# First tile of a three-stage layer on 8 cores: constants on SyncE's queue, eight row buffers, loads in order of use, and row statistics one subtile later

## The edit

- The constants (with the two gain vectors and the bias) are issued by SyncE into its own queue. The controller weights leave the group of constants and are loaded last, behind Wo; they are first read in stage B.
- The first eight subtiles of x get eight separate buffers: XP, and buffers that stage A doesn't use for something else until later. Their loads wait for nothing.
- GpSimd issues x rows and weight blocks in one order: x 0 to 3, block 0 of Wg, Wq, Wk, the first half of Wv, x 4 and 5, the second half of Wv, block 1, x 6 and 7, blocks 2 and 3, Wo, controller.
- ScalarE does the sums of squares of four subtiles ahead of slot 0 instead of six, and then one in a slot for subtile s+5 instead of s+6. VectorE scales subtile s+4 in slot s, ahead of the second mask, where it scaled subtile s+5 behind the second half of the residual sum. GpSimd's `xpload` and `rinv` go behind its products in each slot.

Left out of the diff: the semaphore list, the renaming of the semaphores of the Wq and Wk blocks into one for each pair, and the wait for Wo that now also counts the controller.

```diff
...
@@ -185,13 +185,27 @@
         "d_yr d_yr7 d_xu0 d_xu1 d_xv0 d_xv1 d_rx d_f10 d_f11 d_f20 d_f21 d_f22 d_f23 d_ou0 d_ou1 "
         "g_P p_sel v_sel s_sel p_f1 g_ms g_bh g_bd p_f2 v_ib s_ib d_pm d_px0 d_px1 d_px2 v_inn g_px p_sct v_oz v_cst v_cag g_c1 g_c2 g_crs s_out"
     ).split()}
-    NCONST = len(CN) + 4
+    NCONST = len(CN) + 3
 
     def xwbuf(n):
         return XN[n % 2][:, :] if n in (NS - 4, NS - 3) else XP[n % 2][:, :] if n in (NS - 2, NS - 1) else XW[n % 2]
 
     def xwsem(n):
         return ("d_xv0", "d_xv1", "d_xu0", "d_xu1")[n - NS + 4] if n >= NS - 4 else "d_xw%d" % (n % 2)
+
+    def xwcount(n):
+        return 32 if n >= NS - 4 else 16 * (n // 2 + 2)
+
+    def xbuf(n):
+        if n < 8:
+            return (XP[0][:, :], XP[1][:, :], XW[0], XW[1], X2[0], X2[1], XS[0], XS[1])[n]
+        return XP[n % 2][:, :]
+
+    def xsem(n):
+        return ("d_xp0", "d_xp1", "d_xw0", "d_xw1", "d_xu0", "d_xu1", "d_xv0", "d_xv1")[n] if n < 8 else "d_xp%d" % (n % 2)
+
+    def xcount(n):
+        return 16 if n < 8 else 16 * (n // 2 - 2)
 
     def hs(h):
         return slice(h * 64, (h + 1) * 64)
...
@@ -245,7 +259,7 @@
 
             def wout(bank, half):
                 if w == 0 and half == 0:
-                    e.wait_ge(S["d_wo"], 16)
+                    e.wait_ge(S["d_wo"], 32)
                 e.wait_ge(S["s_o"], 2 * w + 2)
                 for kc in range(NKC):
                     i = e.matmul(bank[:, :], OT[w % 2][:, kc, :], WO[:, kc, half * 512:(half + 1) * 512],
...
@@ -628,7 +642,7 @@
             e.wait_ge(S["g_r"], n + 1)
             if n >= 2:
                 e.wait_ge(S["p_x"], n - 1)
-            e.tensor_scalar(XN[n % 2][:, :], XP[n % 2][:, :], ST[:, n:n + 1], 32.0,
+            e.tensor_scalar(XN[n % 2][:, :], xbuf(n), ST[:, n:n + 1], 32.0,
                             ALU.mult, ALU.mult).then_inc(S["v_xn"], 1)
 
         def hevict(n):
@@ -640,10 +654,14 @@
 
         e.memset(RR[:, :, 0:1], 0).then_inc(S["v_r0"], 1)
         e.wait_ge(S["v_r0"], 1)
-        for n in range(4):
-            xnorm(n)
-            hevict(n)
-        xnorm(4)
+        xnorm(0)
+        xnorm(1)
+        hevict(0)
+        xnorm(2)
+        hevict(1)
+        xnorm(3)
+        hevict(2)
+        hevict(3)
 
         for s in range(NSLOT):
             t, j = s // 4, s % 4
...
@@ -778,6 +796,8 @@
                 scan(2 * s + 1)
                 dqk(2 * s)
                 sqq(2 * s + 1)
+            if s + 4 < NS:
+                xnorm(s + 4)
             if gl:
                 amask(1)
                 state(1, 0)
@@ -788,8 +808,6 @@
                 hevict(s + 4)
             if wo:
                 x2half(1)
-            if s + 5 < NS:
-                xnorm(s + 5)
             if pj:
                 dqk(2 * s + 1)
 
@@ -964,17 +982,17 @@
 
     def scalar_A(e):
         P0, P1, PSS, PTR, PS0, PS1, PO, PU = PK
-        e.wait_ge(S["d_const"], 16 * NCONST)
 
         def xsq(n):
-            e.wait_ge(S["d_xp%d" % (n % 2)], 16 * (n // 2 + 1))
+            e.wait_ge(S[xsem(n)], xcount(n))
             if n >= 2:
                 e.wait_ge(S["p_x"], n - 1)
-            e.activation(XN[n % 2][:, :], XP[n % 2][:, :], AF.Square,
+            e.activation(XN[n % 2][:, :], xbuf(n), AF.Square,
                          accum_out=ST[:, n:n + 1]).then_inc(S["s_ss"], 1)
 
-        for n in range(6):
+        for n in range(4):
             xsq(n)
+        e.wait_ge(S["d_const"], 16 * NCONST)
 
         for s in range(NSLOT):
             t, j = s // 4, s % 4
@@ -1061,6 +1079,8 @@
                 kcopy(2 * s + 1)
                 expqk(2 * s)
                 vcopy(0)
+                if s == 0:
+                    xsq(4)
                 lnq(2 * s + 1)
                 lnk(2 * s + 1)
             if gl:
@@ -1068,8 +1088,8 @@
             if pj:
                 vcopy(1)
                 expqk(2 * s + 1)
-            if s + 6 < NS:
-                xsq(s + 6)
+            if s + 5 < NS:
+                xsq(s + 5)
 
     def scalar_B(e):
         join_A(e)
@@ -1141,11 +1161,8 @@
 
 
     def gpsimd_A(e):
-        for k in CN:
-            e.dma_start(out=CN[k][:, :], in_=dC[k]).then_inc(S["d_const"], 16)
-
         def xpload(n):
-            e.dma_start(out=XP[n % 2][:, :], in_=dxt[n * 128:(n + 1) * 128, :]).then_inc(S["d_xp%d" % (n % 2)], 16)
+            e.dma_start(out=xbuf(n), in_=dxt[n * 128:(n + 1) * 128, :]).then_inc(S[xsem(n)], 16)
 
         def xwload(n):
             if n >= NS - 4:
@@ -1164,40 +1181,28 @@
             e.wait_ge(S["g_ra"], n + 1)
             e.tensor_tensor(ST[:, n:n + 1], ST[:, n:n + 1], CN["cols"][:, 1:2], ALU.pow).then_inc(S["g_r"], 1)
 
-        xpload(0)
-        xpload(1)
-        e.dma_start(out=GA[:, :], in_=dW["ga"].rearrange("(c p) -> p c", p=128),
-                    allow_slow_non_contiguous=True).then_inc(S["d_const"], 16)
-        e.dma_start(out=GF[:, :], in_=dW["gf"].rearrange("(c p) -> p c", p=128),
-                    allow_slow_non_contiguous=True).then_inc(S["d_const"], 16)
-        e.dma_start(out=FBC[:, :], in_=dW["fb"].rearrange("e s f -> (e s) f")
-                    .rearrange("(j two) f -> (two f) j", two=2),
-                    allow_slow_non_contiguous=True).then_inc(S["d_const"], 16)
-        e.dma_start(out=CTL[:, :, :], in_=dW["ctl"].rearrange("(c p) e s -> p c (e s)", p=128)
-                    ).then_inc(S["d_const"], 16)
+        for n in range(4):
+            xpload(n)
         wload(WG, "Wg", "d_wg0", 0, 256)
-        wload(WQ, "Wq", "d_wq0", 0, 256)
-        wload(WK, "Wk", "d_wk0", 0, 256)
+        wload(WQ, "Wq", "d_wqk0", 0, 256)
+        wload(WK, "Wk", "d_wqk0", 0, 256)
+        wload(WV, "Wv", "d_wv", 0, 512)
+        xpload(4)
+        xpload(5)
         e.wait_ge(S["d_const"], 16 * NCONST)
-        rinv(0)
-        rinv(1)
-        e.wait_ge(S["v_xn"], 1)
-        xpload(2)
-        e.wait_ge(S["v_xn"], 2)
-        xpload(3)
-        wload(WV, "Wv", "d_wv", 0, 1024)
-        rinv(2)
-        rinv(3)
-        e.wait_ge(S["v_xn"], 3)
-        xpload(4)
-        e.wait_ge(S["v_xn"], 4)
-        xpload(5)
+        for n in range(4):
+            rinv(n)
+        wload(WV, "Wv", "d_wv1", 512, 1024)
         for b in range(1, 4):
             wload(WG, "Wg", "d_wg%d" % b, b * 256, (b + 1) * 256)
-            wload(WQ, "Wq", "d_wq%d" % b, b * 256, (b + 1) * 256)
-            wload(WK, "Wk", "d_wk%d" % b, b * 256, (b + 1) * 256)
+            wload(WQ, "Wq", "d_wqk%d" % b, b * 256, (b + 1) * 256)
+            wload(WK, "Wk", "d_wqk%d" % b, b * 256, (b + 1) * 256)
+            if b == 1:
+                xpload(6)
+                xpload(7)
         wload(WO, "Wo", "d_wo", 0, 1024)
-        rinv(4)
+        e.dma_start(out=CTL[:, :, :], in_=dW["ctl"].rearrange("(c p) e s -> p c (e s)", p=128)
+                    ).then_inc(S["d_wo"], 16)
         w1v = dW["w1"].rearrange("(k p) c -> p k c", p=128)
         w2v = dW["w2"].rearrange("(k p) c -> p k c", p=128)
         for s in range(NSLOT):
@@ -1210,11 +1215,8 @@
                     c0, c1 = FBLK[b]
                     e.dma_start(out=W1[:, :, c0:c1], in_=w1v[:, :, c0:c1]).then_inc(S["d_w12_%d" % b], 16)
                     e.dma_start(out=W2[:, :, c0:c1], in_=w2v[:, :, c0:c1]).then_inc(S["d_w12_%d" % b], 16)
-            if s + 6 < NS:
-                e.wait_ge(S["v_xn"], s + 5)
-                xpload(s + 6)
-            if s + 5 < NS:
-                rinv(s + 5)
+            if s == 0:
+                rinv(4)
             if LAG_G <= s < NS:
                 xwload(s - LAG_G)
             if s == NS - 3:
@@ -1228,6 +1230,11 @@
                     e.wait_ge(S["s_ek"], h + 1)
                     e.tensor_tensor(KT[t % 2][:, h % 8, :], KR[h % 2][:, :], EK[:, :],
                                     ALU.mult).then_inc(S["g_k"], 1)
+            if 2 <= s and s + 6 < NS:
+                e.wait_ge(S["v_xn"], s + 5)
+                xpload(s + 6)
+            if s + 5 < NS:
+                rinv(s + 5)
             w = s - LAG_W
             if w >= 0:
                 e.wait_ge(S["v_x2"], 2 * w + 2)
@@ -1374,6 +1381,17 @@
 
 
     def sync_prog(e):
+        for k in ("cols", "ident"):
+            e.dma_start(out=CN[k][:, :], in_=dC[k]).then_inc(S["d_const"], 16)
+        e.dma_start(out=GA[:, :], in_=dW["ga"].rearrange("(c p) -> p c", p=128),
+                    allow_slow_non_contiguous=True).then_inc(S["d_const"], 16)
+        for k in ("bdm", "maskc", "bdP", "tie"):
+            e.dma_start(out=CN[k][:, :], in_=dC[k]).then_inc(S["d_const"], 16)
+        e.dma_start(out=GF[:, :], in_=dW["gf"].rearrange("(c p) -> p c", p=128),
+                    allow_slow_non_contiguous=True).then_inc(S["d_const"], 16)
+        e.dma_start(out=FBC[:, :], in_=dW["fb"].rearrange("e s f -> (e s) f")
+                    .rearrange("(j two) f -> (two f) j", two=2),
+                    allow_slow_non_contiguous=True).then_inc(S["d_const"], 16)
         for w in range(NS):
```

(18 more changed lines are left out.)

## What the kernel has to compute

```python
def _gla(h, Wq, Wk, Wv, Wg, Wo):
    q = _l2norm((h @ Wq).reshape(B, T, N_HEADS, D_K))
    k = _l2norm((h @ Wk).reshape(B, T, N_HEADS, D_K))
    v = (h @ Wv).reshape(B, T, N_HEADS, D_V)
    alpha = jax.nn.sigmoid(h @ Wg).reshape(B, T, N_HEADS, D_K)
    # per step: S = a_t * S + k_t (x) v_t ; o_t = S . q_t
    return o @ Wo

def _L0_attn_ref(x, Wq, Wk, Wv, Wg, Wo, w1, w2, w3, g_attn, g_ffn):
    h = _rmsnorm(x, g_attn)
    x = x + _gla(h, Wq, Wk, Wv, Wg, Wo)
    h = _rmsnorm(x, g_ffn)
    return x + jax.nn.silu(h @ w1) * (h @ w2) @ w3

x = _layernorm(x + _L0_attn_ref(x, ...))     # x: (16, 2048, 1024) f32
x = _layernorm(x + _L0_ffn_ref(x, ...))      # grouped expert block: controller, f1, f2, bias
```

## Where the time went without the edit

| | |
|---|---|
| time, median of 3 runs (lowest to highest) | 2367.89 us (2364.92 to 2378.57) |
| the profiled execution: time, span of its slowest core | 2365.85 us, 2364.3 us |
| PE busy | 2049.5 us (87%) |
| DVE busy | 1179.7 us (50%) |
| ACT busy | 769.8 us (33%) |
| POOL busy | 577.9 us (24%) |
| DMA | 140.16 MB, mean 59 GB/s |

### One profiled run, no edit

How to read it: one execution, slowest core, us unless ns; L and a number is a source line. 1 busy time by engine, 2 the same in 40 slices (tenths; PEclk the granted TensorE clock), 3 DMA queues, 4 the chain that set the end, 5 groups by cost and what they waited for, 6 DMA issues and landing times.

```text
span 2364.3 us, 45824 instructions; the slowest of 8 cores (2347.3 to 2364.3 us)
## 1 busy us (share of the span) xinstructions
PE 2049.5 (87%) x15712; PEld 998.3 (42%) x15712; DVE 1179.7 (50%) x2131; ACT 769.8 (33%) x1394; POOL 577.9 (24%) x748
## 2 busy tenths in 40 slices
PE   2489999999899884799999999999999976878776
PEld 1244444444444442344444444444444436742222
DVE  1367777787887773233333333333333233545555
ACT  1365445455454430211111111111020104645554
POOL 4133234234233232000000000000000112446554
PEclk9799999999999987899999999999999978978988
DMA  9812211212211239911010101010101089234443
GB/s 110 108 19 42 41 41 42 45 37 47 46 37 37 50 60 152 161 35 37 20 37 12 44 11 45 11 45 11 45 11 36 13 214 157 43 66 101 101 101 101
DMA packets 98255, 140.16 MB, mean 59 GB/s; under 512 B 10384, under 2 KB 49936, under 8 KB 98032
## 3 DMA queue, kind: packets, MB, share of 16 engines
q0 software_dynamic: 50640, 68.46, 20.1%
q1 hardware_dynamic: 47392, 68.77, 10.3%
HBM read 155.71 MB, written 42.47 MB: 84 GB/s over the span
## 4 chain that ended last, share of the span: by engine, by line
PE 64%; DVE 12%; issue 9%; DMA 9%; ACT 2%; POOL 2%; DVEq 1%; SPq 1%; ACTq 0%; POOLq 0%
PE PK L460 13%; PE PK L490 13%; PE PK L466 13%; PE PK L233 9%; DMA y<-OU 4%; PE PK L531 3%; PE PK L241 3%; DMA XP<-x 3%; DVE AM L715 3%; DVE BF L671 2%; DVE TS L727 2%; PE PK L517 2%; DVE SS L730 2%; PE PK L251 1%; DMA X2L<-x2d 1%
## 5 line engine op out<-in xcount | busy, mean ns | idle before, releaser
L1095 ACT ACTIVATE SL<-PK 128x512 bf16<-128x512 f32 (+1 forms) x176 | 105.1, 597 | 755.8 <-PE PK L460 755.8
L852 DVE TENSOR_TENSOR UB<-SL,PK 128x512 bf16<-128x512 bf16 (+1 forms) x176 | 120.9, 687 | 435.0 <-PE PK L466 435.0
L460 PE MATMUL PK<-H,W 128*128 128x512 bf16 (+1 forms) x1408 | 334.6, 381 | 1.6 <-DVE H L811 1.6
L466 PE MATMUL PK<-H,W 128*128 128x512 bf16 (+1 forms) x1408 | 333.2, 379 | 0.0
L490 PE MATMUL PK<-W,UB 128*128 128x512 bf16 x1408 | 306.6, 379 | 0.0
L466 PEld LDWEIGHTS PK<-H,W 128*128 128x128 bf16 (+1 forms) x1408 | 138.3, 98 | 166.5 <-issue 1.3
L490 PEld LDWEIGHTS PK<-W,UB 128*128 128x128 bf16 x1408 | 136.8, 98 | 165.7 <-issue 3.3
L460 PEld LDWEIGHTS PK<-H,W 128*128 128x128 bf16 (+1 forms) x1408 | 134.5, 98 | 158.3 <-issue 9.7
L1226 POOL TENSOR_TENSOR QT<-QR,EQ 128x512 bf16<-128x512 bf16 x64 | 73.6, 1150 | 515.1 <-ACT EQ L1031 515.1
L233 PE MATMUL PK<-HT,WQ 128*128 128x512 bf16 x512 | 138.2, 419 | 35.7 <-ACT UF L989 34.1
L251 PE MATMUL PK<-WO,OT 128*128 128x512 bf16 x512 | 126.8, 393 | 2.1 <-DVE permreg L752 1.3
(11 more groups left out here) (144 smaller groups left out, 3116.9 us busy)
## 6 DMA issues: line engine op xcount, KB each, us to landing
F<-f POOLq DMA_DIRECT2D x8, 2048.0 KB, 20.1
y<-OU SPq DMA_DIRECT2D x32, 512.0 KB, 4.2
W<-w POOLq DMA_DIRECT2D x10, 1024.0 KB, 48.3
XP<-x POOLq DMA_DIRECT2D x34, 256.0 KB, 4.9
x2d<-permreg SPq DMA_DIRECT2D x32, 256.0 KB, 2.1
xsd<-permreg SPq DMA_DIRECT2D x32, 256.0 KB, 2.4
X2L<-x2d SPq DMA_DIRECT2D x32, 256.0 KB, 3.2
XSL<-xsd SPq DMA_DIRECT2D x32, 256.0 KB, 2.8
```

The source lines that it names most:

```text
L460: i = e.matmul(PK[2 * (mc % 2)][0:rows, :], W1[:, kc, mc * 128:mc * 128 + rows], H2[t % 2][:, kc, :], start=(kc == 0), stop=(kc == NKC - 1))
L466: i = e.matmul(PK[2 * (mc % 2) + 1][0:rows, :], W2[:, kc, mc * 128:mc * 128 + rows], H2[t % 2][:, kc, :], start=(kc == 0), stop=(kc == NKC ...
L852: e.tensor_tensor(UB[0:rows, mc, :], SL[k % 2][0:rows, :], PK[2 * (mc % 2) + 1][0:rows, :], ALU.mult).then_inc(S["v_u"], 1)
L1095: e.activation(SL[k % 2][0:rows, :], PK[2 * (mc % 2)][0:rows, :], AF.Silu).then_inc(S["s_silu"], 1)
```

## On the chip

The kernel now needs 1.2% less time.

The changed kernel took 2341.76 us (median of 4 runs, 2338.72 to 2342.81) against 2366.40 us (2364.24 to 2378.57): a ratio of 0.9883, 95% interval 0.9848 to 0.9918. It is 24.6 us faster; 54 were forecast.

The account below looks back on a forecast made before the run. The prediction took the loads, on one full queue, to bound the opening, and VectorE to be on the chain in the slots. From 2368 us it took 44 for the opening and 10 for the slots: 2314 us, range 2293 to 2338.

Parts of the forecast that it names:

- The opening: First hundred microseconds, bound by loads: reordered loads put slot 1 near 57 instead of 101 us, 44 us won.
- the slots: VectorE and GpSimd order per 128-token slot: up to 13 us lost to row scaling, 29 us won at most, 10 net.
- Slot 0 should start near 37 us: Opening: slot 0 starts near 37 us, then takes the next slots' period of 17.3 us.
- 50 us of loading: Opening: some 6.5 of 12.85 MB stand ahead of slot 1, about 50 us of the loading time.
- strongest way to a slower kernel: Constants on the second queue land at 70 us, slots lose 13 us, TensorE stalls 1 us each: 2385 us; slower: chance 0.02.
- a clamp freed of GpSimd's addition: Slots: VectorE's second clamp, 1.63 us against 0.55 for the first, no longer overlaps GpSimd's addition: 29 us won, some lost again.

Follow-up runs that it names:

- the pause put back: The changed kernel with the load of x subtile 5 moved behind Wo, so ScalarE again stands still between slots 0 and 1: 2347.76 to 2358.91 us, ratio 0.9969.

## Afterwards

### Why the prediction was right in direction and wrong in size

The opening was forecast to give 44 us, the slots 10, together 2314 us (2293 to 2338). Measured: 2341.76 us, faster by 24.6 us.

**Main cause: one 16 KB constant, moved to SyncE's queue, landed at 39.2 us, and every engine waited for it.** With the bias of stage C taken out of the common wait, and nothing else altered, the kernel took 2303.49 and 2307.03 us where the change, run beside it, took 2322.38 to 2329.77 us: about 20 us. The failed step is "Slot 0 should start near 37 us". It took for granted that constants on another queue land no later than before, when the last one, a controller load, landed at 24.1 us. Slot 0 (a slot is the work on 128 tokens) started at 51.5 us, and slot 2 came 26.0 us earlier on a core at full clock (117.1 to 91.1 us) instead of 44.

With the bias counted apart slot 2 came 44.8 us earlier: the term of 44 us had the right size once no constant held the start. That is partly luck. The prediction let slot 0 start at 37 us and take 17.3 us, which makes 54 and not the 57 us it gives for slot 1, and it took 50 us of loading for the bound. In that run slot 0 started at 31.0 us and took 24.4 us, to 55.4, and the chain of waits has no load in it between 18.7 and 55.4 us: the preparation of the rows and slot 0 itself took that time.

The prediction named the late constants itself, as its strongest way to a slower kernel (constants that "crawl beside the weights"), but only as an extreme, with a landing at 70 us and 2385 us for the kernel, which it doesn't add up, and left nothing for it in the sum. The list of DMA issues before would have warned: there the 16 KB of the bias took 11.2 us to land, and 512 KB of weights 20.7 us.

Why it was late: SyncE's queue moved the constants as 6,992 packets for 0.13 MB, which is about one packet for each 4-byte element of the bias and the two gain vectors (6,144) and each row of the rest. Beside the weights, these packets took turns with GpSimd's one for one. The two queues on core 3 (packets, MB, share of 16 engines): the change from 22 to 26 us, the change from 34 to 36 us, when the loads issued so far ran out, and the bias counted apart from 34 to 36 us, where they didn't run out:

```profile
q0 software_dynamic: 873, 0.56, 111.2%
q1 hardware_dynamic: 871, 0.00, 29.4%
...
q0 software_dynamic: 131, 0.23, 64.3%
q1 hardware_dynamic: 801, 0.00, 27.4%
...
q0 software_dynamic: 227, 0.33, 103.1%
q1 hardware_dynamic: 228, 0.00, 14.7%
```

The counts of the two queues there are equal to within five packets in each 4 us from 10 to 34 us. In the same 2 us, SyncE's queue moved 801 packets where the weights dried up and 228 where they went on. So the thousands of small packets waited for their turns between the weights' packets, and with the weights never pausing the bias took 38.5 us instead of 31.2 (on core 3). In GpSimd's queue, ahead of x and weights, the same constants were some 300 packets (313 up to 14 us), with next to nothing beside them; the bias landed 9.9 us after its issue, and slot 0 began at 34.65 us. That run changed the number of packets and what moves beside them; what each alone is worth wasn't measured. The Trainium skill, page "DMA: Bandwidth & Descriptors", section "Queues, rings and completion order", says that each DMA engine takes turns between the queues that have work, a packet at a time. The trace agrees: 873 packets beside 871.

**Second cause: two cores at a granted clock of 0.81.** The time is that of the slowest core, and cores 0 and 1 ran at 0.81 from 81 to 243 us, between the two levels 1.2 and 2.4 GHz (0.5 and 1.0), after a stretch (55 to 81 us) with PE busy for 19.5 of 26 us at a mean of 0.93 on core 0. That stretch doesn't set them apart: core 3, which stayed at full clock, had 20.0 of 26 us at 0.93. Core 0 lost 14.3 us on core 3 between slots 2 and 31. The other three executions of that occasion have no rows by stretch, but in each of them four to six cores show the same low clock over the whole span (0.948 to 0.956, the others 0.962 to 0.967). The prediction had no term for it and could not have read it from the trace before: there TensorE was busy for 0.7 of the 25 us from 75 to 100 us. The same program, run again, showed no 0.81 on any core and took 2326.26 us, a ratio of 0.9838 (0.9805 to 0.9871); that is 15.5 us less than the first time, with the kernel before at the same time on both occasions (2366.40 and, on the second, 2365.00 us). What sets it off stays open, the chip that the program ran on included: kernels with the pause put back, with the old slot order and with the constants in one queue ran without it too, but so did the change itself.

The Trainium skill, page "TensorE: Matmul & The Clock Gate", part "The HAM clock gate", knows such a third state: 13/16 of the clock, for a whole die, once three of its cores run dense matmuls, and as long as they do. The value agrees (0.81). In the profiled execution the rest doesn't: it held two of the die's four cores, and it ended at 243 us with the load unchanged (PE busy 141.9 of the next 157 us at 1.00).

**The slots: right in size, in part by another way.** Slots 2 to 31 became 11.2 us shorter on core 3 (719.6 to 708.4 us), against 10 forecast. With the old slot order in the new opening they took 716.6 us, so the order itself is worth 8.2 us. The mechanism that was forecast, a clamp freed of GpSimd's addition, shows on core 3 from 200 to 800 us (line, engine, operation, count | busy us, mean ns | idle before), clamp and state product before, then after:

```profile
L664 DVE TENSOR_SCALAR UF<-UF 128x512 f32<-128x512 f32 x48 | 53.8, 1120 | 74.2 <-ACT UF L989 74.2
...
L730 DVE TENSOR_TENSOR SS<-TS,EE 128x256 bf16<-128x256 f32 x94 | 50.4, 536 | 10.1 <-DVE TS L727 0.5
```

```profile
L682 DVE TENSOR_SCALAR UF<-UF 128x512 f32<-128x512 f32 x48 | 28.7, 597 | 73.6 <-ACT UF L1007 73.6
...
L748 DVE TENSOR_TENSOR SS<-TS,EE 128x256 bf16<-128x256 f32 x96 | 64.8, 675 | 10.3 <-DVE TS L745 0.5
```

The clamp got back 25.1 us in 24 slots, as forecast (29 for 27 slots); 14.4 of it went to the state product that GpSimd's addition now meets. The Trainium skill, page "SBUF — State Buffer", section "SBUF: two separate sides", says that one of VectorE's port pairs is shared with GpSimd and locked for a whole instruction, so the other waits. The trace agrees: the state product went from 0.44 to 1.18 us where it met the addition.

Only a part of the 8.2 us came straight from there. In the 23 slots that ran at a granted clock of 1.00 with either order, the new order took 3.8 us less, under 0.2 us a slot. The other 4.5 us lie in the six slots in which one of the two orders, or both, ran at a mean of 0.93 to 0.94, as slot 10 of core 3 (old order, then new; stretch, its us, PE, PEld, DVE, ACT, POOL busy, granted clock, DMA share, GB/s):

```profile
274.50:300.47 25.97, 24.35 (x200) 11.71 (x198) 20.07 (x41) 12.63 (x24) 8.94 (x9) 0.93 0.21 43
```

```profile
274.60:299.43 24.83, 22.83 (x200) 11.28 (x198) 19.48 (x40) 12.61 (x24) 9.10 (x9) 1.00 0.22 44
```

The old order had five such slots from 2 to 30, the new one two, and the kernel before eight. The prediction has no term for these dips, and why the new order has fewer of them isn't shown.

**The sum, by measured terms,** on the slowest core of each profiled execution (core 1 before, core 0 after): slot 2 came 22.1 us earlier (117.45 to 95.39 us); slots 2 to 31 took 3.4 us more (719.2 to 722.6), the gain of some 11 us less the 14 us of the clock; and what follows took 8.5 us less (1527.7 to 1519.2). That makes 27.1 us, the difference of the two spans (2364.3 and 2337.2 us). Nothing shows that the last term comes from the change: in the execution after it, this rest differs from core to core between 1509.4 and 1524.8 us.

### What to carry to other kernels

A wait that covers a group of loads costs what its slowest member costs: list each member's landing time, and leave out of the group what is read only much later. Moving small scattered loads to a second queue beside a full one can make them later, not earlier; put a price on their landing there, from the packets and not from the bytes, one of them for one of the full queue's. When a pause disappears from the opening, read the granted clock of every core, for the slowest core sets the time. When slots get shorter, compare those that ran at the same granted clock before the gain is put down to an engine.

### What the runs showed of the hardware that was not expected

- Constants of 0.13 MB made 6,992 packets on SyncE's queue and some 300 on GpSimd's; the 16 KB bias took 31.2 us on the first beside weights (core 3) and 9.9 us on the second ahead of them.
- Two queues moved the same number of packets beside each other (873 and 871 in 4 us), though the ones were weights and the others mostly 4 bytes each.
- In the profiled execution, a granted clock of 0.81 on two of eight cores for 162 us at the head of stage A, then 1.00 under the same load; none when the same program ran again.
